# A list schedule with several lines per call, offsets per kind of phase, and causal stacks by quad

## The diff under test

Each call's phases are divided into lines (`LINES`); order is kept within a line, and lines of one call are as free against each other as those of different calls. Where the old order implied a dependence, it is now written down as a need. The tie between blocks that can start within the same tick (0.078 us) goes by an offset per kind of phase and engine (`PULL`), one per call (`CALL_PULL`) and 0.23 of the chain's length; before, it went by chain length alone, at exactly equal start. The model's estimated durations are changed, with a delay after each block, a load time between TensorE phases and a clock of 0.95. The arena grows from 15300 to 18208 columns and is laid out anew: the causal stacks are one array by quad of heads, in the place of the product sets, local weights have a place of their own, and split queries and keys have two homes. Product sets 0 to 5 go through two buffers, later ones through four. The programs of the engines (not shown) take one phase at a time in place of running through a call's phases.

```diff
+RS = 2
+SET_AT = [q % 2 if q < 6 else (q - 4) % RQ for q in range(len(SETS))]
+USED_BY = [max((k for k in range(q) if SET_AT[k] == SET_AT[q]), default=None) for q in range(len(SETS))]
+FIRST_OF = [SET_AT.index(r) for r in range(RQ)]
...
-        p.put(("qk", m), ("PE", 1.75, *turned), ("ACT", 0.55))
+        p.put(("qk", m), ("PE", 1.72, *turned), ("ACT", 0.48))
...
-        if q >= RQ:
-            needs.append(("prod", q - RQ, "PE"))
+        if USED_BY[q] is not None:
+            needs.append(("prod", USED_BY[q], "PE"))
...
+AFTER = {"PE": 0.2, "DVE": 0.13, "ACT": 0.16, "POOL": 0.1, "SP": 0.0, "DMA": 0.0}
+LOAD, CLOCK = 0.1, 0.95
+TICK, DEPTH = 0.078, 0.23
+PULL = {
+    ("A", "ACT"): {"sT": 730},
+    ("A", "DVE"): {"prod": 2330},
+    ("A", "PE"): {"tS": 1545.8, "pA": -2110, "pr": -630},
+    ("B", "DVE"): {"S": 1140, "pr": 330},
+    ("B", "PE"): {"turn": 1070, "S": 2980, "ST": 590, "pr": 230},
+    ("F", "ACT"): {"hid": 1230},
+    ("F", "DVE"): {"lg": 2160, "eo": -1470},
+    ("F", "PE"): {"turn": 740, "hid": 983.2, "dec": 4990},
+}
+CALL_PULL = {
+    "A": [-4050, 2690, 0, 0, -446.1, 0, 0, 0],
+    "B": [0, 0, 0, 0, 0, 0, -630, 0],
+    "F": [0, 0, 0, 0, 0, 0, 109.2, 0, 0, 0, 0, 0, 0, -1500, 0, 0],
...
-    if u.stage == "A" and first == (("prod", 0), "DVE"):
-        needs.append((prev, ("on", TT - 1), "PE"))
...
+    if u.stage == "A" and prev.stage == "B":
+        if engine == "DVE" and name[0] == "prod" and name[1] in FIRST_OF:
+            needs.append((prev, ("ST", TT * SET_AT[name[1]] + TT - 1, 0), "PE"))
...
+LINES = {
+    "A": {"prod": 1, "sT": 1, "tS": 2, "p": 2, "write": 2, "read": 3, "pA": 4, "pB": 4, "oT": 4, "far": 5, "far_den": 6,
+          "on": 7, "oNT": 8, "pr": 9},
+    "B": {"S": 1, "mx": 1, "mT": 2, "ST": 3, "PV": 4, "oT": 4, "on": 5, "oNT": 6, "pr": 7},
+    "F": {"hid": 1, "gexp": 2, "gates": 2, "gT": 3, "gb": 3, "eo": 4, "ln_b": 5},
...
+        return PULL.get((u.stage, engine), {}).get(kind, 0) + CALL_PULL[u.stage][u.nth] - DEPTH * rank[x]
...
-                if e != "DMA":
+                if e == "PE":
+                    t = max(t + LOAD, free[e] + (LOAD if tiled(x[0], x[1]) != last_tiled else 0.0))
+                elif e != "DMA":
                     t = max(t, free[e])
-                key = (t, -rank[x])
+                key = (int(t / TICK + 0.5), first[x])
...
-        done[x] = t + blocks[x]
+        done[x] = t + blocks[x] / (CLOCK if e == "PE" else 1.0) + AFTER[e]
...
-        ARENA = {"AB": 15300, "F": 8890}
+        ARENA = {"AB": 18208, "F": 8890}
...
+        stacks = part(2 * H * T // 2, at=STACKS).bitcast(bf16).rearrange("p (g s h t) -> p g s h t", g=QUADS, s=2, h=4)
```

More of the change, by code:

```diff
@@ L147, in project @@
     def project(m):
-        p.put(("qk", m), ("PE", 1.75, *turned), ("ACT", 0.55))
+        p.put(("qk", m), ("PE", 1.72, *turned), ("ACT", 0.48))
     def values(n):
-        p.put(("v", n), ("PE", 1.75, *turned), ("ACT", 0.55))
+        p.put(("v", n), ("PE", 1.72, *turned), ("ACT", 0.48))
     project(0)
@@ L166, in local_phases @@
         if q == 8:
-            p.put("shift", ("SP", 2.5, ("v", 1, "ACT")), ("DMA", 3.0))
+            p.put("shift", ("SP", 2.5, ("v", 1, "ACT")), ("DMA", 4.0))
     for kind, i in TILES:
         if kind == "tS":
-            p.put(("tS", i), ("PE", 0.8, *[("sT", g, "ACT") for g in range(2 * NG)]),
-                  ("DVE", 2.3, *([("write", i - 2, "DMA"), ("far", i - 2, "POOL")] if i >= 2 else [])))
+            p.put(("tS", i), ("PE", 0.62, ("v", 1, "PE"), *[("sT", g, "ACT") for g in range(2 * NG)]),
+                  ("DVE", 2.0, *([("write", i - 2, "DMA"), ("far", i - 2, "POOL"), ("far_den", i - 2, "DVE")]
+                                 if i >= 2 else [])))
         elif kind == "p":
-            p.put(("p", i), ("ACT", 0.8, ("tS", i, "DVE")))
+            p.put(("p", i), ("ACT", 0.68, ("tS", i, "DVE")))
             p.put(("write", i), ("SP", 0.4, ("p", i, "ACT")), ("DMA", 2.2))
@@ L199, in causal_phases @@
     for m in range(4):
-        p.put(("qk", m), ("PE", 1.75, *turned), ("ACT", 0.55), ("DVE", 0.61))
+        p.put(("qk", m), ("PE", 1.72, *turned), ("ACT", 0.58), ("DVE", 0.67))
     for n in range(2):
-        p.put(("v", n), ("PE", 1.75), ("DVE", 0.8))
+        p.put(("v", n), ("PE", 1.72, *turned), ("DVE", 0.67))
     for m in range(4):
@@ L254, in causal_phases @@
     for kind, i in OUTPUTS:
-        output_phases(p, kind, i, ([("oT", g, "ACT") for g in range(QUADS)], []))
+        output_phases(p, kind, i, ([("oT", g, "ACT") for g in range(QUADS)], []), False)
     return p.table
@@ L263, in expert_phases @@
     for m in range(KF):
[L264 to L267, removed]
+        p.put(("enc", m), ("PE", 1.72, *[("turn", k, "ACT") for k in range(KD)]), ("ACT", 0.6))
+    p.put("cont", ("PE", 3.43, *[("enc", m, "ACT") for m in range(KF)]), ("ACT", 1.15), ("DVE", 0.6))
+    p.put("rh", ("PE", 0.86, ("cont", "ACT")), ("ACT", 0.6))
+    p.put("lg", ("PE", 0.9, ("rh", "ACT")), ("DVE", 2.85))
     for kind, n in EXPERTS:
@@ L302, in setup_phases @@
     p.put("small", ("DVE", 3.0))
-    p.put("scaled", ("DVE", 4.0))
+    p.put("scaled", ("DVE", 1.4))
     p.put("split", ("DVE", 5.0))
@@ L352, in between_calls @@
         return needs
+    for same in [x for x in at[:n] if x.stage == u.stage][-1:]:
+        if u.stage == "A":
+            if first == (("qk", 0), "PE"):
+                needs.append((same, ("prod", len(SETS) - 1), "PE"))
+            if first == (("v", 0), "PE"):
+                needs.append((same, ("oNT", TT - 1), "PE"))
+            if first == (("prod", 0), "DVE"):
+                needs.append((same, ("oT", TT - 1), "PE"))
+        else:
+            if first == (("turn", 0), "PE"):
+                needs.append((same, ("on", TT - 1), "PE") if prev.stage == "A" else (same, ("S", H - 1, 2), "PE"))
+            if first == (("v", 0), "PE"):
+                needs.append((same, ("PV", len(STEPS) - 1), "PE"))
     if first == ("stats", "DVE"):
@@ L357, in between_calls @@
         if prev.stage == "B":
[L358 to L365, removed]
@@ L366, in between_calls @@
-    if u.stage == "A" and first == (("prod", 0), "DVE"):
-        needs.append((prev, ("on", TT - 1), "PE"))
[L368 to L375, removed]
+            needs.append((prev, ("out", 2), "DMA"))
@@ new lines, in between_calls @@
+    if first == (("turn", 0), "PE"):
+        needs.append((prev, ("v", 1), "PE"))
+    if engine == "PE" and name in (("on", 0), ("on", 1)):
+        needs.append((prev, ("oNT", name[1] + 2), "PE"))
+    if engine == "PE" and name in (("oNT", 0), ("oNT", 1)):
+        needs.append((prev, ("pr", name[1] + 2), "PE"))
+    if u.stage == "A" and prev.stage == "B":
+        if engine == "DVE" and name[0] == "prod" and name[1] in FIRST_OF:
+            needs.append((prev, ("ST", TT * SET_AT[name[1]] + TT - 1, 0), "PE"))
+        if first in ((("tS", 0), "PE"), ("shift", "SP")):
+            needs.append((prev, ("PV", len(STEPS) - 1), "PE"))
@@ new lines, in between_calls @@
+    if u.stage == "B" and prev.stage == "A":
+        if first == (("stack", 0), "SP"):
+            needs.append((prev, ("oT", TT - 1), "PE"))
+        if first == (("mx", 0), "DVE"):
+            needs.append((prev, ("on", TT - 1), "DVE"))
+    if u.stage == prev.stage == "B":
+        if engine == "SP" and name[0] == "stack":
+            needs.append((prev, ("PV", TT * name[1] + TT - 1), "PE"))
+        if engine == "PE" and name[0] == "ST" and name[1] < RS and name[2] == 0:
+            needs.append((prev, ("PV", len(STEPS) - RS + name[1]), "PE"))
+        if first == (("mT", 0), "PE"):
+            needs.append((prev, ("ST", len(STEPS) // 2, 0), "PE"))
+        if first == (("PV", 0), "PE"):
+            needs.append((prev, ("on", TT - 1), "PE"))
+        if first == (("on", 0), "PE"):
+            needs.append((prev, ("pr", TT - 1), "DVE"))
@@ L406, in fills_of, with line_of, tiled @@
     return [phase], "DVE"
+LINES = {
[3 more added lines that the diff above has]
+    "F": {"hid": 1, "gexp": 2, "gates": 2, "gT": 3, "gb": 3, "eo": 4, "ln_b": 5},
+    "setup": {},
+}
+def line_of(u, phase):
+    kind = phase[0] if isinstance(phase, tuple) else phase
+    return u, LINES[u.stage].get(kind, 0)
+def tiled(u, phase):
+    kind = phase[0] if isinstance(phase, tuple) else phase
+    return kind in ("prod", "PV", "eo") or u.stage == "A" and kind == "oT"
 def ordered():
@@ L446, in ordered, with urgency @@
             ranked(x)
+    def urgency(x):
+        u, name, engine = x
+        kind = name[0] if isinstance(name, tuple) else name
+        return PULL.get((u.stage, engine), {}).get(kind, 0) + CALL_PULL[u.stage][u.nth] - DEPTH * rank[x]
+    first = {x: urgency(x) for x in blocks}
     done, free, order, fills = {}, {e: 0.0 for e in queues}, {e: [] for e in queues}, {}
@@ L477, in ordered @@
         for e, of in queues.items():
-            for u, line in of.items():
-                if heads[e][u] == len(line):
```

(205 more changed lines are left out.)

1112 lines of the change are left out of this document (458 added, 654 removed).

## What the kernel has to compute

```python
x = x + attn_a(layernorm(x))    # 16 heads; each row sees 44 earlier rows, at offsets 0..40, 96, 128, 384
x = x + ffn(layernorm(x))       # encode 256 -> 512 -> 64, 8 experts (top 2) 64 -> 256 -> 64, decode to 256, layernorm
x = x + attn_b(layernorm(x))    # 16 heads, causal softmax attention, biased projections
x = x + ffn(layernorm(x))       # the same weights again
# attn_a: scores = sum_d q[t] * k[t - delta_j] * (1 + scale_embed[j]) / sqrt(16) + pos_bias[j]; softmax over j
```

## Where the time went without the edit

| what | value |
|---|---|
| time, median of 3 runs | 1934.95 us (1934.87 to 1941.15) |
| the profiled execution: own time, span | 1931.68 us, 1929.6 us |
| TensorE matmul busy | 1686.2 us, 87% of the span |
| VectorE / ScalarE / GpSimd busy | 1294.0 / 803.3 / 125.1 us |
| mean granted TensorE clock | 0.951 |
| products of query and keys on VectorE (line 1237) | 397.7 us in 240 instructions |

### Profiler output for the unedited kernel

One profiled execution on the slowest core, in us unless ns is written; L12 is line 12 of the kernel. 1 busy time (PEld: TensorE's weight loads), 2 busy tenths in 40 slices (PEclk: granted clock), 3 DMA queues, 4 the chain that ended last, 5 costly groups with the idle time before them and its releaser, 6 DMA issues. The chain is left out here.

```text
span 1929.6 us, 28636 instructions
## 1 busy us (share of the span) xinstructions
PE 1686.2 (87%) x10769; PEld 886.9 (46%) x10800; DVE 1294.0 (67%) x3138; ACT 803.3 (42%) x1473; POOL 125.1 (6%) x155
## 2 busy tenths in 40 slices
PE   4589879889999899999899899998899798997976
PEld 1153544345543654446353554436444255453443
DVE  6958763885769756786759757696666855746433
ACT  1123326244454345344453445444454153543623
POOL 1010110011000100001000110002000111000000
PEclk9899878999999999999999999999999899998988
DMA  8210250015000430014200250005200024104000
GB/s 299 81 72 13 108 168 3 13 74 180 24 24 13 166 110 25 13 55 155 68 24 13 108 168 3 23 13 208 69 24 1 13 107 152 29 2 132 3 12 12
DMA packets 50143, 133.99 MB, mean 69 GB/s; under 512 B 6184, under 2 KB 22504, under 8 KB 45352
## 3 DMA queue, kind: packets, MB, share of 16 engines
q1 hardware_dynamic: 50008, 132.16, 20.7%
HBM read 80.99 MB, written 46.04 MB: 66 GB/s over the span
## 5 line engine op out<-in xcount | busy, mean ns | idle before, releaser
L1237 DVE TENSOR_TENSOR arena_AB<-qT,kT 128x2048 f32<-128x2048 f32 (+3 forms) x240 | 397.7, 1717 | 30.0 <-PE bank L1543 17.3
L1459 PE MATMUL bank<-arena_F,kept 128*128 128x512 f32 (+1 forms) x544 | 263.9, 610 | 18.1 <-ACT arena_F L972 4.9
L1295 DVE CUSTOM_DVE_ANT_0 bank<-bank,causal_b 128x512 f32<-128x512 f32 (+3 forms) x512 | 234.6, 523 | 45.7 <-PE bank L1617 44.5
L1543 PE MATMUL bank<-arena_AB,slot_w 128*32 128x512 f32 x1408 | 203.6, 620 | 49.1 <-DVE arena_AB L1237 48.5
L1088 ACT ACTIVATE arena_F<-bank,kept 128x512 f32<-128x512 f32 x256 | 168.9, 691 | 136.7 <-PE bank L1459 134.0
L1053 ACT ACTIVATE arena_AB<-bank 128x512 f32<-128x512 f32 (+1 forms) x352 | 177.3, 574 | 77.8 <-PE bank L1633 76.7
L1459 PEld LDWEIGHTS bank<-arena_F,kept 128*128 128x128 f32 (+1 forms) x544 | 92.5, 188 | 119.5 <-issue 91.7
L1617 PE MATMUL bank<-arena_AB 96*128 96x512 bf16 (+3 forms) x512 | 126.8, 338 | 18.9 <-DMA arena_AB<-stacks 10.8
L1631 PE MATMUL bank<-arena_AB 99*128 99x256 bf16 (+3 forms) x512 | 130.3, 311 | 8.0 <-DMA arena_AB<-maxima 7.7
L1459 PE MATMUL bank<-cont_hi,we 128*128 128x512 f32 x256 | 127.7, 499 | 3.6 <-DVE arena_AB L1295 2.6
L1728 PE MATMUL bank<-arena_F,kept 128*64 128x512 f32 x512 | 126.0, 613 | 4.4 <-ACT arena_F L1088 3.4
(11 more groups left out here) (191 smaller groups left out, 2457.4 us busy)
## 6 DMA issues: line engine op xcount, KB each, us to landing
arena_AB<-band SPq DMA_DIRECT2D x32, 1344.0 KB, 6.0
arena_AB<-stacks SPq DMA_DIRECT2D x64, 384.0 KB, 8.7
stacks<-arena_AB SPq DMA_DIRECT2D x48, 256.0 KB, 2.9
band<-arena_AB SPq DMA_DIRECT2D x32, 328.0 KB, 2.2
stacks<-xnT SPq DMA_DIRECT2D x32, 256.0 KB, 2.8
band<-kT SPq DMA_DIRECT2D x4, 1352.0 KB, 20.3
stacks<-xn SPq DMA_DIRECT2D x16, 256.0 KB, 3.7
kept<-kept_pack SPq DMA_DIRECT2D x1, 3797.0 KB, 18.9
```

The lines of the kernel that those rows point to most:

```text
L1237: ins = nc.vector.tensor_tensor(prod[i % RQ][:, col:col + c, :], qT[:, hf, :].unsqueeze(1).broadcast_to([P, c, T]), k, ALU.mult)
L1295: ins = nc.vector.tensor_tensor_reduce(out=s, in0=s, in1=causal[:, (TT - 1 - i) * P:T], scale=-1.0, scalar=BIG, op0=ALU.add, op1=ALU.min, ...
L1459: ins = nc.tensor.matmul(out(ps), w, x, start=n == 0, stop=n == len(pairs) - 1)
L1543: ins = nc.tensor.matmul(ps[HS * col:HS * (col + 1), :], slot_w[:, slot(n), :], prod[i % RQ][:, col, :], start=r == 0, stop=False, skip_gr ...
```

## Forecast, written ahead of the run

The prediction took TensorE to bound the stretch from 200 to 1800 us. It took 60 us of idle time and 15 us of clock, together 75 us, off 1935 for 1860 us, with a range of 1800 to 1915 us.

## Timing with the edit

The kernel now needs 9.9% less time.

The change makes the kernel faster by a tenth: 1745.99 us (median of 4 runs, 1745.44 to 1746.21) against 1938.05 us for the kernel before in the same runs, ratio 0.9007, 95% interval 0.8983 to 0.903. The granted clock rose from 0.951 to 0.98 over the profiled execution.

A forecast was written before the change was run, and what follows sets the result against it.

The forecast's parts named there:

- the forecast's three terms: Over the whole kernel: 60 us less TensorE idle time, 15 us back from the clock, TensorE's work unchanged; together 75 us.
- TensorE bounds the middle, order is what changes, products for the next call can start early: From 200 to 1800 us TensorE is busy 1444.1 of 1600 us; next products may start after the first causal quads.
- The two ends: First 200 us and last 130 us: 57.9 and 30.0 us of TensorE idle time, expected to stay.
- About two thirds: TensorE's waits for products (48.5 us), normalised outputs (20.0), turned outputs (12.5), stacks (10.8): 60 of 91.8 us filled.
- The clock term, 15 us: Fewer pauses raise the granted clock: 12.5 us from 200 to 400 us (0.89 against 0.96), 15 us with some elsewhere.
- TensorE's work stays: On TensorE: the change leaves the arithmetic alone and moves only order, so no work is saved.
- The way to end slower, products waiting twice as long: Products late on VectorE, first six sets sharing two buffers: 48.5 us more waiting, about 1983 us; slower by over 0.5%: 0.11.

## Looking back

### Why the prediction had the direction and missed the size

The forecast was 1860 us, 75 us faster, with a range down to 1800; measured were 192 us, 1746 us. The main cause of the measured outcome is the new order, which keeps TensorE supplied: its idle time fell by 92 us, its loss from the lower clock level by 49 us, and its busy time for the same matmuls, counted at full clock, by 45.5 us. The offsets, which decide which of many free phases fills the place where it would have waited, are the part without which none of it came: with the offsets taken out and all else kept, the kernel took 1960.5 us, slower than the 1938 of the kernel before. Of the forecast's three terms (60 us of idle time, 15 of clock, none of work) all were too small, the last two by most.

- **TensorE bounds the middle, order is what changes, products for the next call can start early: right.** TensorE was busy for 1324.7 us of the middle's 1400 after the change. One line per call and engine, with offsets searched anew, took 1847 us; products held until the causal call's end, with offsets searched anew, took 1835 us. Each step costs about half of the gain, 101 and 89 us, and taking out the offsets costs 214 us, so these prices are not shares that add up to 192. The two ends, which the forecast left as they are, changed little: idle time went from 57.9 to 47.4 us in the first 200 us and from 30.0 to 28.7 us in the last 130 to 143 us.
- **"About two thirds" of four waits, 60 us: nearly right for these, too small for the whole.** Waits for products, normalised outputs, turned outputs and stacks fell from 91.8 to 40.7 us, by 51. Another 41 us net of idle time went from waits that were not in the sum: those in front of the turned gates (13.3 us before), for parts of the maxima (10.3) and for turned outputs on their way through ScalarE (8.4) no longer appear in the list, while some others grew. These are not short ones alone: pauses of over 1 us, all causes together, fell from 126.6 to 57.0 us.
- **The clock term, 15 us: this size failed.** It was taken from one window's mean clock, 0.89 against the mean of 0.96 in the middle, as if 0.96 cost nothing. By the clock's records that window held 16.2 us of excess and the middle 59.6 us. Over the whole span the records showed 189 us at the lower of the two levels (1.2 of 2.4 GHz) before, 146 of them busy, and 68.5 after, 48.5 of them busy: half the difference is 49 us. The longest such stretch before set in at 269.5 us, between pauses of 1.5 and 2.5 us, and held for 30.7 us among pauses of 0.3 to 3.5 us; from 270 to 290 us TensorE was busy for 12.5 us of the 20. The Trainium skill, page "TensorE: Matmul & The Clock Gate", section "What's actually happening", says that the default state is throttled "and activity releases the throttle"; the traces agree in the main, with TensorE idle for 13.0, 12.6 and 8.7% of the span and the mean clock at 0.916, 0.951 and 0.98 in the run without offsets, before and after. The order is not strict: with one line per call and the offsets kept, 14.4% were idle at 0.924.
- **"TensorE's work stays": this step failed.** The instructions stayed, but at full clock their busy time fell by 45.5 us, from 1613.1 to 1567.6. A matmul took longer after a pause and after a change of the array's form. In the kernel before, at full clock, a 128x256 f32 matmul of the projection added 216 ns to the busy time right behind another and 483 ns after a pause (medians), a 128x128 f32 turn 110 and 328 ns; the pauses fell from 296 to 223. Without idle time in front, a 128x512 f32 matmul ended 429 ns after the one before it (median) where all columns had been in use and 627 ns after it where only a part had; a 99x256 bf16 one 112 and 216 ns. Changes between the two forms fell from 660 to 428. When the schedule was no longer charged for them, the count rose to 652 and the work at full clock by 27 us, or 0.12 us for each of the 224. As an estimate from these figures, 232 fewer changes at 0.12 us and 73 fewer pauses at 0.22 to 0.27 us make 44 to 48 us, which is about the 45.5. The Trainium skill, page "TensorEngine Tiling (Array Packing)", section "Key Properties", says that a change of tiling mode drains the engine; the traces agree as far as time shows it, with 0.1 to 0.2 us added after one.
- **The way to end slower, products waiting twice as long: it didn't happen.** Product waits fell to 32.1 us. With the offsets taken out they rose to 65.9 us, a third more than the 48.5 before and not twice as much, and that kernel was slower than the one before.

### What to carry to other kernels

In this kernel, with a fixed order on several engines, freeing the order was worth nothing by itself: without priorities it took 1960 us instead of 1938. Read idle time, time at the lower clock level and changes of the array's form as three separate terms, since all three moved with the order; the busy time of the first engine is not a floor as long as what pauses and changes add lies inside it. When one part of a tuned combination is taken back, fit the rest to it before the part is priced: one line per call seemed to cost 225 us and cost 101 with offsets that fitted it.

### What the runs showed of the hardware

- A change from matmuls on part of the array's columns to matmuls on all of them added 0.10 us (99x256 bf16, 216 against 112 ns) to 0.20 us (128x512 f32, 627 against 429 ns) to the next matmul, by the medians of the kernel before at full clock; a schedule with 224 more changes (both directions counted) had 27 us more work at full clock, part of which may be its 36 more pauses.
- A matmul right after a pause counted for more: 483 against 216 ns (128x256 f32, 26 such), 328 against 110 ns (128x128 f32, four such), by the medians of the kernel before at full clock.
- Where pauses of 0.3 to 3.5 us repeated, in the kernel before, the clock stayed at the lower level for 30.7 us, and TensorE was busy for 12.5 of 20 us in its first two thirds; in the run without offsets 330.5 of 1957 us were at that level, 17% of the span.
